# Mamba stage of a fused four-layer kernel: C-row remainders on TensorE, the root on ScalarE, 1+exp kept in PSUM, part of the softplus correction moved, B rows loaded singly

### What does this kernel compute?

```python
def rms_norm(x, w): return x * rsqrt(mean(x * x, -1) + EPS) * w
def selective_scan(u, dt, A, Bm, Cm, Dp):
    dA = exp(dt[..., None] * A)
    dBu = (dt * u)[..., None] * Bm[:, :, None, :]
    h_t = dA_t * h_{t-1} + dBu_t;  y_t = einsum('bdn,bn->bd', h_t, C_t)
    return y + u * Dp
def mamba_mixer(h, ...):
    u, gate = split(h @ inproj_w.T)
    u = silu(causal_conv4(u) + conv_b)
    dt_r, Bm, Cm = split(u @ xproj_w.T)
    dt = softplus(dt_r @ dtproj_w.T + dtproj_b)
    return (selective_scan(u, dt, -exp(A_log), Bm, Cm, Dp) * silu(gate)) @ outproj_w.T
for i in range(2): h = h + mamba_mixer(rms_norm(h, norm_w[i]), ...)
```

### What does the change do?

C rows: the high bf16 part is taken off by TensorE. It puts ident times ssm into PSUM and adds minus_high times parts, and ScalarE rounds the result into the middle part, and then likewise into the low part; VectorE's remainder and low_part are gone. The inverse root is exp(-0.5 ln(x/D + EPS)) on ScalarE, one row earlier than before. 1+exp is written into the two PSUM banks W and its logarithm into a new tile. The rounding loss is taken in two halves from PSUM, and VectorE subtracts the first half from pos, GpSimd the second. B rows are loaded one by one into a ring of four tiles. Positions in the tables move.

```diff
-MAMBA_VECTOR = {"sum_squares": 1, "gate_output": 2, "residual": 5, "remainder": 6, "low_part": 8, "rounding_loss": 10}
-MAMBA_SCALAR = {"squares": 1, "stage_gate": 1, "activate": 8, "high_part": 13, "normalise": 14, "middle_part": 15,
-                "softplus0": 17, "softplus1": 18, "softplus_exp": 19, "softplus_one": 21, "copy_xT": 22, "softplus_log": 24,
-                "stage_u0": 26, "stage_u1": 29}
-MAMBA_POOL = {"inverse_rms": 6}
-MAMBA_TENSOR = {"output": 1, "project_ssm": 3, "project_dt": 5, "skip": 7, "transpose": 7, "project_u0": 9, "project_u1": 11,
-                "project_gate": 13}
+MAMBA_VECTOR = {"gate_output": 2, "residual": 4, "sum_squares": 10, "rounding_loss": 12}
+MAMBA_SCALAR = {"stage_gate": 7, "activate": 9, "high_part": 13, "normalise": 19, "middle_part": 15, "squares": 10,
+                "softplus0": 22, "low_part": 17, "softplus1": 23, "softplus_exp": 23, "softplus_one": 25,
+                "softplus_log": 25, "copy_xT": 29, "stage_u0": 31, "stage_u1": 31}
+MAMBA_TENSOR = {"output": 1, "project_ssm": 2, "take_high": 3, "project_dt0": 3, "take_middle": 3, "project_dt1": 6,
+                "skip": 6, "transpose": 11, "project_u0": 11, "project_u1": 11, "project_gate": 15}
-LOAD = 2
+LOADED = 4
...
-                rows_of_b = b_rows[k].ap()[g * LOAD:(g + 1) * LOAD].partition_broadcast(P)
-                sp.dma_start(Bs[g % 2][:], rows_of_b).then_inc(b_loaded[g % 2], 16)
+                    wait_all(sp, sp_passed, (dbu_ready, r * NS + (RING + n - LOADED + 1)))
+                sp.dma_start(Bs[n % LOADED][:], b_rows[k].ap()[n].partition_broadcast(P)).then_inc(b_loaded[n % LOADED], 16)
...
-            def inverse_rms(r):
-                wait_all(pool, pool_passed, (ssq_ready, r + 1))
-                nc.gpsimd.tensor_scalar(rstd[:], ssq[:], 1.0 / D, EPS, ALU.mult, ALU.add).then_inc(var_eps, 1)
-                pool.wait_ge(var_eps, r + 1)
-                nc.gpsimd.tensor_tensor(rstd[:], rstd[:], half[:], ALU.pow).then_inc(rstd_ready, 1)
             def exact_part(r):
-                nc.gpsimd.tensor_tensor(pos[:], pos[:], ex[:], ALU.subtract).then_inc(exact_part_ready, 1)
+                nc.gpsimd.tensor_tensor(pos[:, 1], pos[:, 1], ex[:, 1], ALU.subtract).then_inc(exact_part_ready, 1)
...
+            def inverse_rms(r):
+                nc.scalar.activation(log_var[:], ssq[:], ACT.Ln, bias=eps[:, 0:1], scale=1.0 / D).then_inc(log_var_ready, 1)
+                act.wait_ge(log_var_ready, r + 1)
+                nc.scalar.activation(rstd[:], log_var[:], ACT.Exp, scale=-0.5).then_inc(rstd_ready, 1)
...
             def middle_part(r, k):
-                act.wait_ge(rest_ready, r + 1)
-                nc.scalar.copy(parts[k][m, :], rest[m, :]).then_inc(mid_ready, 1)
-                act.wait_ge(lo_ready, r)
-                nc.scalar.copy(mid[lo, :], rest[lo, :]).then_inc(mid_tmp, 1)
+                act.wait_ge(high_taken, r + 1)
+                nc.scalar.copy(parts[k][m, :], W1[m, :]).then_inc(mid_ready, 1)
+            def low_part(r, k):
+                act.wait_ge(middle_taken, r + 1)
+                nc.scalar.copy(parts[k][lo, :], W1[lo, :]).then_inc(lo_ready, 1)
...
-                nc.scalar.add(one_ex[:], ex[:], 1.0).then_inc(one_ex_ready, 1)
+                nc.scalar.add(W[:], ex[:], 1.0).then_inc(one_ex_ready, 1)
...
-            def remainder(r, k):
-                nc.vector.tensor_tensor(rest[:], W1[0:DT0, :], parts[k][:], ALU.subtract).then_inc(rest_ready, 1)
-            def low_part(r, k):
-                nc.vector.tensor_tensor(parts[k][lo, :], rest[lo, :], mid[lo, :], ALU.subtract).then_inc(lo_ready, 1)
             def rounding_loss(r):
-                dve.wait_ge(one_ex_ready, r + 1)
-                nc.vector.scalar_tensor_tensor(ex[:], one_ex[:], -1.0, ex[:], ALU.add, ALU.subtract).then_inc(lost_ready, 1)
+                dve.wait_ge(log_ready, r + 1)
+                nc.vector.scalar_tensor_tensor(W0, W0, -1.0, ex[:, 0], ALU.add, ALU.subtract).then_inc(lost_ready, 1)
+                nc.vector.scalar_tensor_tensor(ex[:, 1], W1, -1.0, ex[:, 1], ALU.add, ALU.subtract).then_inc(lost_ready, 1)
+                dve.wait_ge(lost_ready, r * NC + 1)
+                nc.vector.tensor_tensor(pos[:, 0], pos[:, 0], W0, ALU.subtract).then_inc(exact0_ready, 1)
...
+            def take_high(r, k):
+                pe.wait_ge(hi_ready, r + 1)
+                nc.tensor.matmul(W1[0:DT0, :], net.ident[0:DT0, 0:DT0], ssm[0:DT0, :], start=True, stop=False)
+                nc.tensor.matmul(W1[0:DT0, :], minus_high[:], parts[k][:], start=False, stop=True).then_inc(high_taken, 1)
+            def take_middle(r, k):
+                pe.wait_ge(mid_ready, r + 1)
+                nc.tensor.matmul(W1[0:DT0, :], net.ident[0:DT0, 0:DT0], ssm[0:DT0, :], start=True, stop=False)
+                nc.tensor.matmul(W1[0:DT0, :], minus_both[:], parts[k][:], start=False, stop=True).then_inc(middle_taken, 1)
             def project_dt(r, c):
+                    pe.wait_ge(lo_ready, r + 1)
...
             def transpose(r):
-                pe.wait_ge(dt_ps_read, r * NC)
+                pe.wait_ge(lost_ready, r * NC)
```

More of the change, by code:

```diff
@@ L459, in mamba_stage @@
         pick_row = sb("pick_row", [DT0, NS])
-        half = sb("half", [P, T])
+        minus_high, minus_both = sb("minus_high", [DT0, DT0], BF16), sb("minus_both", [DT0, DT0], BF16)
+        eps = sb("eps", [P, 1])
         sq = sb("sq", [P, T, D])
         ssq = sb("ssq", [P, T])
+        log_var = sb("log_var", [P, T])
         rstd = sb("rstd", [P, T])
@@ L473, in mamba_stage @@
         ssm = sb("ssm", [P, S])
-        rest = sb("rest", [DT0, S])
-        mid = sb("mid", [DT0, S], BF16)
         pos = sb("pos", [P, NC, S])
         ex = sb("ex", [P, NC, S])
-        one_ex = sb("one_ex", [P, NC, S])
-        Bs = [sb(f"Bs{k}", [P, LOAD, S]) for k in range(2)]
+        log_ex = sb("log_ex", [P, NC, S])
+        Bs = [sb(f"Bs{k}", [P, S]) for k in range(LOADED)]
         Cs = sb("Cs", [P, NP, S])
@@ L484, in mamba_stage @@
         hs = [sb(f"hs{k}", [P, NC, S]) for k in range(RING)]
+        w_conv = hs[RING - 1][:, :, 0:NC * P]
         hC = [sb(f"hC{k}", [P, NC, S]) for k in range(2)]
@@ L487, in mamba_stage @@
         yg = sb("yg", [P, NC, S])
-        W0, W1, Cb = bank("W0", S), bank("W1", S), bank("Cb", S)
+        W = bank("W", NC, S)
+        W0, W1 = W[:, 0], W[:, 1]
+        Cb = bank("Cb", S)
         Y = bank("Y", NC, S)
@@ L493, in mamba_stage @@
         decay_ready = sem("decay_ready")
-        sq_ready, ssq_ready, var_eps, rstd_ready = sem("sq_ready"), sem("ssq_ready"), sem("var_eps"), sem("rstd_ready")
+        sq_ready, ssq_ready, log_var_ready, rstd_ready = sem("sq_ready"), sem("ssq_ready"), sem("log_var_ready"), sem("rstd_ready")
         xn_ready, xT_ps_ready, xT_ready = sem("xn_ready"), sem("xT_ps_ready"), sem("xT_ready")
         proj_ready, staged, silu_done, ssm_ready = sem("proj_ready"), sem("staged"), sem("silu_done"), sem("ssm_ready")
-        hi_ready, rest_ready, mid_ready = sem("hi_ready"), sem("rest_ready"), sem("mid_ready")
-        mid_tmp, lo_ready = sem("mid_tmp"), sem("lo_ready")
+        hi_ready, high_taken, mid_ready = sem("hi_ready"), sem("high_taken"), sem("mid_ready")
+        middle_taken, lo_ready = sem("middle_taken"), sem("lo_ready")
         dt_ps_ready, dt_ps_read = sem("dt_ps_ready"), sem("dt_ps_read")
@@ L501, in mamba_stage @@
         log_ready, lost_ready = sem("log_ready"), sem("lost_ready")
-        exact_part_ready, dt_ready, dtu_ready = sem("exact_part_ready"), sem("dt_ready"), sem("dtu_ready")
-        b_stored, b_loaded = sem("b_stored"), [sem(f"b_loaded{k}") for k in range(2)]
+        exact0_ready, exact_part_ready, dt_ready, dtu_ready = sem("exact0_ready"), sem("exact_part_ready"), sem("dt_ready"), sem("dtu_ready")
+        b_stored, b_loaded = sem("b_stored"), [sem(f"b_loaded{k}") for k in range(LOADED)]
         dbu_ready, da_ready = sem("dbu_ready"), sem("da_ready")
@@ L513, in rows @@
             first()
-            body(0, 0, False, True, True)
+            body(0, 0, False, True, True, True)
             with eng.Fori(0, B // 2 - 2) as i:
                 for k in range(2):
[L517 to L520, removed]
+                    body(i * 2 + (k + 1), 1 - k, True, True, True, True)
+            body(B - 3, 1, True, True, True, False)
+            body(B - 2, 0, True, True, False, False)
+            body(B - 1, 1, True, False, False, False)
         LOADS = 12
@@ L553, in load_c, with load_b @@
                 sp.dma_start(Cs[:], c_rows[k].ap().partition_broadcast(P)).then_inc(c_loaded, 16)
-            def load_b(r, k, g):
-                if isinstance(r, int) and r == 0 and g < 2:
+            def load_b(r, k, n):
+                if isinstance(r, int) and r == 0 and n < LOADED:
                     wait_all(sp, sp_passed, (b_stored, 32))
@@ L560, in load_b, with body @@
                     wait_all(sp, sp_passed, (b_stored, r * 32 + 32))
```

(129 more changed lines are left out.)

26 lines of the change are left out of this document (8 added, 18 removed).

### What does the profiler show before the change?

One profiled execution on the slowest core, in us unless ns is written; L12 is line 12 of the kernel. 1 busy time (PEld: TensorE's weight loads), 2 busy tenths in 40 slices (PEclk: granted clock), 3 DMA queues, 4 the chain that ended last, 5 costly groups with the idle time before them and its releaser, 6 DMA issues. The chain is left out here.

```text
span 6288.7 us, 75042 instructions
## 1 busy us (share of the span) xinstructions
PE 4963.1 (79%) x18060; PEld 2301.2 (37%) x18060; DVE 4826.4 (77%) x6452; ACT 3595.4 (57%) x5430; POOL 4083.8 (65%) x2199
## 2 busy tenths in 40 slices
PE   4488877888887588778887777509999788789999
PEld 4233333333333233333333333204444456534443
DVE  6599999999999699999999999854444344465655
ACT  3566676666666466667666666304444344344444
POOL 5699999999999599999999999760000000012222
PEclk7799999999999799999999999859999877789999
DMA  8122222222222122222222222100000000000000
GB/s 212 53 97 91 91 91 91 91 87 94 91 84 98 62 91 88 92 92 88 91 94 85 94 90 87 69 27 0 0 0 0 1 0 0 11 4 6 6 5 7
DMA packets 121643, 386.72 MB, mean 61 GB/s; under 512 B 33976, under 2 KB 35193, under 8 KB 113366
## 3 DMA queue, kind: packets, MB, share of 16 engines
q1 hardware_dynamic: 121558, 385.71, 17.7%
HBM read 374.64 MB, written 11.01 MB: 61 GB/s over the span
## 5 line engine op out<-in xcount | busy, mean ns | idle before, releaser
L619 POOL TENSOR_TENSOR m_dBu<-m_dtu,m_Bs 128x1024 f32<-128x1024 f32 x1024 | 2475.4, 2443 | 110.3 <-DMA m_Bs<-m_b_rows 79.8
L873 DVE TENSOR_TENSOR_SCAN m_hs<-m_dA,m_dBu 128x512 f32<-128x512 f32 x2048 | 2389.3, 1207 | 122.6 <-ACT m_dA L758 118.3
L758 ACT ACTIVATE m_dA<-m_dt,m_decay 128x512 f32<-128x512 f32 x2048 | 1373.9, 687 | 570.3 <-DVE m_hs L873 562.5
L1006 PE MATMUL m_Y<-m_hC,ident 128*128 128x512 f32 x3072 | 1586.9, 642 | 46.0 <-DVE m_yg L890 46.0
L882 DVE TENSOR_TENSOR m_hC<-m_hs,m_Cb 128x1024 f32<-128x1024 f32 x768 | 917.5, 1195 | 4.7 <-PE m_Cb L992 4.7
L1419 ACT ACTIVATE f_hid<-f_h_ps 128x1024 f32<-128x1024 f32 x512 | 525.5, 1027 | 687.0 <-PE f_h_ps L1692 677.5
L992 PE MATMUL m_Cb<-m_parts,m_pick 96*128 96x512 bf16 x768 | 306.5, 399 | 699.1 <-DVE m_hC L882 697.3
L1006 PEld LDWEIGHTS m_Y<-m_hC,ident 128*128 128x128 f32 x3072 | 614.8, 202 | 507.9 <-issue 424.0
L1692 PE MATMUL f_h_ps<-f_xc,f_w1s 64*128 64x512 f32 x2048 | 652.4, 672 | 0.1
L1563 DVE TENSOR_TENSOR f_xc<-f_xT,f_c_ps 128x512 f32<-128x512 f32 x384 | 263.5, 686 | 495.7 <-PE f_c_ps L1683 483.8
L630 POOL TENSOR_TENSOR m_hC_pool<-m_hs,m_Cs 128x1024 f32<-128x1024 f32 x256 | 604.6, 2362 | 9.4 <-PE m_Y L1013 9.4
(11 more groups left out here) (240 smaller groups left out, 7177.4 us busy)
## 6 DMA issues: line engine op xcount, KB each, us to landing
m_Bs<-m_b_rows SPq DMA_DIRECT2D x512, 512.0 KB, 3.6
m_Cs<-m_c_rows SPq DMA_DIRECT2D x64, 1024.0 KB, 4.5
ids<-in_id_syscall SPq DMA_DIRECT2D x16, 512.0 KB
ids<-in_id_opcode SPq DMA_DIRECT2D x16, 512.0 KB
ids<-in_id_event SPq DMA_DIRECT2D x16, 256.0 KB
ids<-in_id_fault SPq DMA_DIRECT2D x16, 256.0 KB
ids<-in_id_transition SPq DMA_DIRECT2D x16, 256.0 KB
kept_h<-h SPq DMA_DIRECT2D x16, 256.0 KB, 7.4
```

What stands on the lines that cost most here:

```text
L619: nc.gpsimd.tensor_tensor(dBu[n % RING][:], dtu[:], Bs[g % 2][:, n % LOAD, :].unsqueeze(1).to_broadcast([P, NC, S]), ALU.mult).then_inc(db ...
L758: nc.scalar.activation(dA[:, i % SLOTS, :], dt[k][:, c, :], ACT.Exp, scale=decay[:, c, n:n + 1]).then_inc(da_ready, 1)
L873: nc.vector.tensor_tensor_scan(hs[n % RING][:, c, :], dA[:, i % SLOTS, :], dBu[n % RING][:, c, :], 0.0, ALU.mult, ALU.add).then_inc(scan_d ...
L1006: last = nc.tensor.matmul(Y[:, c, :], net.ident[:], hC[place[n] % 2][:, c, :], start=(n == BY_VECTOR[0]), stop=False)
```

### How fast was the old version?

| | |
|---|---|
| time, median of 3 runs | 6305.1 us (6280.12 to 6306.31) |
| profiled execution: its own time, and its span | 6290.49 us, 6288.7 us |
| VectorE busy in the span | 4826.4 us (77%) |
| GpSimd busy | 4083.8 us (65%) |
| TensorE busy | 4963.1 us (79%) |
| ScalarE busy | 3595.4 us (57%) |
| scans, L873, all 2048 | 2389.3 us, 1207 ns each; idle before them 122.6 us, of it 118.3 for dA |
| products with C on VectorE, L882, all 768 | 917.5 us, 1195 ns each; idle before them 4.7 us |
| root on GpSimd from 1000 to 3000 us, L588 and L590 | 194 and 1018 ns, once for each row |
| GpSimd's idle time for B rows, same stretch | 44.4 us in 32 waits |

### What was expected?

The prediction took VectorE and GpSimd together to bound the kernel. Both fall by 2.8 us a row, 179 us over 64 rows, counted as 175: 6305 - 175 = 6130 us, range 6065 to 6215 in 8 cases of 10.

### What happened to the run time?

Faster: a run takes 3.6% less time than it did.

| | before | after |
|---|---|---|
| time, median | 6297.52 us (4 runs, 6280.12 to 6306.31) | 6072.28 us (4 runs, 6068.09 to 6074.80) |
| ratio | | 0.9641, 95% interval 0.9623 to 0.9658 |
| profiled execution, its span | 6288.7 us | 6070.1 us |

The change takes 225 us off, 3.5 us for each of the 64 rows (32 rows in two layers). The forecast was 6130 us, range 6065 to 6215, so the time lies 7 us inside the lower end of the range.

What follows compares the result with a forecast made beforehand.

Steps and rivals of the forecast that it cites:

- What bounds the kernel: Mamba layers: VectorE (96.5% busy) and GpSimd (96.0%) bound the kernel together, in rows of 58.2 us.
- VectorE's account: VectorE, each row: three instructions of 4.82 us go, three totalling 2.04 us come, net 2.8 us less.
- The hold-up: VectorE's slow two-SBUF-operand instructions and GpSimd's dBu products delay each other; its end saves GpSimd about 1 us a row.
- The mis-sized term: Row gain in the Mamba layers: VectorE and GpSimd fall together by 2.8 us a row, 179 us over 64 rows.
- all three of GpSimd's parts: GpSimd, each row: half a 2.36 us product, 1.2 us of root, about 1 us of hold-up; at least 3 us less.
- VectorE's 2 us of idle time: VectorE before the change: about 56.2 us of work and 2 us idle in each row of 58.2 us.
- The B rows: Wait for B rows, 44.4 us in 34 rows, should shrink, since each load can start earlier.
- The strongest way to the other side: TensorE stops after states 3 and 11; C rows or decays 3.3 us late a row lose all, about 6340 us.

### Why was the prediction right, and where a term was not?

**The main cause.** The kernel became 225 us faster, 3.5 us in each of 64 rows, because a row of the Mamba layers is paced by GpSimd together with VectorE, and the change shortened both. GpSimd lost 3.6 us of work a row: 1.2 us for the root, 1.1 us for half of the subtraction pos - loss (2.36 to 1.28 us), and 1.4 us by which VectorE had held up its 16 dBu products (2444 to 2359 ns each). That is 233 us over 64 rows. VectorE's work fell by 3.1 us (56.2 to 53.1) and its idle time from 2.0 to 1.4 us. Single edits to the changed kernel show that such parts count: with the root back on GpSimd it took 86 us more, and with one operand of one VectorE subtraction read from SBUF and not from PSUM 44 us more. With the C-row split back on VectorE it took 367 us more, but that is no share of the 225 us: the split's low part took up to 3 us in the kernel before and up to 14 us in that run.

**What bounds the kernel.** The prediction said that VectorE and GpSimd bound it together. That holds for the kernel after. Before, GpSimd waited for other engines only 0.35 us a row, so its own chain of 55.9 us work and 1.4 us for B rows was close to the row's 58.1 us by itself, while VectorE stood idle for 2.0 us. After, its chain is 54.5 us, and a loop through both engines is 54.3 us: from VectorE's scan of state 2 to the rounding loss, then GpSimd's pos - loss, dt, dt*u and dBu up to state 2 of the next row, on which the next scan of state 2 waits. Work added inside this loop or to GpSimd's chain cost about its full length: two additions on VectorE at state 4, 1.2 us a row, took 85 us more, the root on GpSimd, 1.2 us a row, 86 us more. The same two additions at state 14, outside the loop, cost 3 us, as they filled the 1.2 us a row in which VectorE had waited for dBu. Nobody ran the old kernel with GpSimd relieved alone, so how the 225 us would split between the engines' parts, one at a time from the old side, stays open.

**VectorE's account.** The prediction took 4.82 us of work a row off VectorE (rounding loss, low part, remainder) and put 2.04 us on it (three half-size instructions), net 2.8 us less. The busy time fell by 3.1 us, and the three new instructions took 690, 678 and 675 ns. This term was right.

**The hold-up.** The prediction read from the trace that VectorE's instructions with two SBUF operands and GpSimd's products held each other up. Right, and shown: with the first half of the rounding loss put into SBUF and not into PSUM, the VectorE subtraction that reads it took 2.18 us at the median and not 0.68. The prediction put GpSimd's part of it at about 1 us a row, which is what the rounding loss cost the dBu beside it (5.66 us for two and not 4.67); the low part cost them 0.5 us more (9.80 for four and not 9.33). The Trainium skill, "SBUF — State Buffer", section "Who interferes with whom", says that a VectorE instruction with two SBUF inputs contends with a GpSimd instruction that reads SBUF, and one with at most one SBUF input does not, outside VectorE's two-port modes. The runs agree, with 2.18 and 0.68 us.

**The mis-sized term: 2.8 us a row for both.** The prediction took VectorE's 2.8 us as the row's gain and said that GpSimd "does not become the limit". GpSimd's 3.6 us were the nearer measure (3.5 us measured), and it stayed a limit: VectorE began to wait 1.2 us a row for dBu. The prediction had priced all three of GpSimd's parts, 1.2, 1.2 and about 1 us, and then not summed them for the result; their sum, 3.4 us, gives 6305 - 64 x 3.4 = 6087 us. It also left VectorE's 2 us of idle time standing, although most of it was waits for decays (25.0 us in 900 us, 1.6 us a row), and these went to 1.1 us in 900. ScalarE, which forms the decays, was itself blocked between them before: it waited 41.2 us in those 900 for TensorE ahead of its copy of the projection, and none after. That this made the decays late was not tested. Instead of 175 us it was 225, which the range still held by 7 us: the direction and the two engines were foreseen, the size of the term was not.

**The B rows.** The prediction that the wait for B rows should shrink was wrong: 1.4 us a row before, 1.6 after. The load of the next B row stands in the queue behind the C rows, 1 MB, and their load waits for GpSimd's last product with the old C rows. With the C load two B rows later the wait was gone, yet the time was only 9 us lower with overlapping intervals, since GpSimd then waited for the rounding loss, 15.9 us in 900: the loop is nearly as long as the chain that it left.

**The strongest way to the other side** was that TensorE, which now stops for ScalarE's roundings of the C rows, makes C rows or decays late by 3.3 us a row. It did not come: VectorE waited at most 1.5 us in 900 for anything ahead of its C products, and 1.1 us for decays. Another danger lay beside it. The low part of the C rows, put back on VectorE in the new order, took 2 to 3 us in most rows and over 13 in 14 of 64, and the kernel became 2.2% slower than the old one.

### What carries over to other kernels?

When two engines both stand at 96%, follow the loop through them: find the instruction whose input comes at the last moment, go back to what its producer waited for, and add up one turn. Work on that loop or on the other engine's full chain cost about its length here. Work elsewhere cost nothing as long as it fitted into the wait that the loop left its engine, even with the engine then 99% busy. And beside a GpSimd that hardly pauses, let a VectorE instruction with two inputs read one of them from PSUM: here a small one with two from SBUF took 2 us or more in place of 0.7, up to 14, and could also delay GpSimd.

### What did the runs show of the hardware?

A VectorE instruction with two SBUF operands does not always get its turn when the GpSimd instruction under way ends. With the low part back on VectorE, this instruction of 0.68 us took 2.69 us at the median over 64 instances, over 13 us in 14 of them and 14.45 us at most. In the instance looked at it ended 0.55 us after six products that GpSimd ran one behind the other. The Trainium skill, "SBUF — State Buffer", section "SBUF: two separate sides", calls the shared pair of ports an exclusive lock, kept by whichever starts first "for the whole instruction". The usual cases fit that. The 14 us do not: a lock held for one of these products would be free after 2.3 us, and VectorE's instruction came through only behind six of them. In the kernel before, the same instruction took 2.94 us at most. Why some rows had this and others not, no run here shows.
